# Output projection as three products of rounded parts and rests

**Profile.** How to read it: one execution, slowest core, us unless ns; L and a number is a source line. 1 busy time by engine, 2 the same in 40 slices (tenths; PEclk the granted TensorE clock), 3 DMA queues, 4 the chain that set the end, 5 groups by cost and what they waited for, 6 DMA issues and landing times.

```text
span 439.1 us, 5983 instructions; the slowest of 8 cores (433.2 to 439.1 us)
## 1 busy us (share of the span) xinstructions
PE 374.6 (85%) x1672; PEld 232.1 (53%) x1672; DVE 241.2 (55%) x534; ACT 164.1 (37%) x317; POOL 258.9 (59%) x352
## 2 busy tenths in 40 slices
PE   1288467799979997899899979998999989989975
PEld 1168345576446644664566446645675646644442
DVE  5466278317744775277737752777477745551121
ACT  1413220243334333532353335333645363534411
POOL 4022900237785678457855785578567866665680
PEclk9998877899999999999999999999999999998996
DMA  7700940093009500840085008400830084000011
GB/s 205 215 25 4 233 100 0 14 210 90 1 18 206 114 1 3 194 118 0 10 194 134 2 0 199 114 1 19 188 86 0 0 188 102 1 2 1 0 49 48
DMA packets 17776, 33.89 MB, mean 77 GB/s; under 512 B 4176, under 2 KB 11344, under 8 KB 17744
## 3 DMA queue, kind: packets, MB, share of 16 engines
q1 hardware_dynamic: 17360, 32.47, 30.8%
q0 software_dynamic: 384, 1.05, 1.1%
HBM read 7.22 MB, written 1.05 MB: 19 GB/s over the span
## 4 chain that ended last, share of the span: by engine, by line
PE 48%; POOL 18%; issue 14%; DVE 6%; SPq 5%; ACT 4%; DMA 3%; POOLq 1%; ACTq 0%; DVEq 0%
POOL acc L893 13%; PE y_ps L523 9%; PE g_ps L452 7%; PE m_ps L483 6%; PE st_ps L507 6%; PE st_ps L508 5%; PE g_ps L542 4%; PE g_ps L531 4%; PE g_ps L466 4%; POOL p_sb L878 3%; SPq L937 2%; ACT p_sb L654 2%; POOL rope L869 2%; DMA w_raw<-wqk 1%; PE g_ps L559 1%
## 5 line engine op out<-in xcount | busy, mean ns | idle before, releaser
L893 POOL TENSOR_TENSOR acc<-acc,p_sb 128x512 f32<-128x512 f32 (+3 forms) x160 | 160.0, 1023 | 31.1 <-PE y_ps L523 24.4
L654 ACT ACTIVATE p_sb<-st_ps 128x512 f32<-128x512 f32 (+3 forms) x160 | 71.0, 468 | 151.1 <-POOL acc L893 80.6
L483 PE MATMUL m_ps<-k,q 128*128 128x512 f32 (+1 forms) x192 | 81.4, 439 | 17.1 <-DVE row_max L807 9.9
L803 DVE CUSTOM_DVE_ANT_0 masked<-m_ps,mask_b 128x128 bf16<-128x128 f32 (+3 forms) x128 | 61.3, 487 | 44.5 <-PE m_ps L483 44.5
L507 PE MATMUL st_ps<-q,k 128*128 128x512 f32 (+1 forms) x192 | 70.4, 371 | 9.3 <-ACT p_sb L654 4.3
L483 PEld LDWEIGHTS m_ps<-k,q 128*128 128x128 f32 x192 | 36.9, 193 | 73.9 <-issue 28.8
L523 PE MATMUL y_ps<-p_sb,v 128*64 128x512 f32 (+3 forms) x320 | 68.2, 488 | 7.8 <-ACT p_sb L654 5.1
L508 PE MATMUL st_ps<-q,k 65*128 65x512 f32 (+1 forms) x192 | 66.1, 349 | 0.0
L878 POOL TENSOR_SCALAR_AFFINE_SELECT p_sb<-p_sb 128x128 f32<-128x128 f32 x112 | 35.8, 325 | 43.3 <-ACT p_sb L654 42.6
L807 DVE TENSOR_REDUCE row_max<-m_ps 128x1 f32<-128x512 f32 x64 | 44.0, 688 | 24.1 <-PE m_ps L483 23.0
L507 PEld LDWEIGHTS st_ps<-q,k 128*128 128x128 f32 x192 | 36.3, 189 | 35.3 <-issue 16.1
(11 more groups left out here) (81 smaller groups left out, 486.1 us busy)
## 6 DMA issues: line engine op xcount, KB each, us to landing
q<-parts SPq DMA_DIRECT2D x92, 128.0 KB, 2.4
k<-parts SPq DMA_DIRECT2D x92, 128.0 KB, 2.4
w_raw<-wqk SPq DMA_DIRECT2D x8, 256.0 KB, 3.8
out_acc<-x SPq DMA_DIRECT2D x2, 512.0 KB, 5.3
wo_sb<-wo SPq DMA_DIRECT2D x1, 1024.0 KB, 10.6
wv_raw<-wv SPq DMA_DIRECT2D x4, 256.0 KB, 4.8
out<-out_acc SPq DMA_DIRECT2D x4, 256.0 KB, 2.2
cos_sb<-cos_t SPq DMA_DIRECT2D x1, 512.0 KB, 7.6
```

The source lines that it names most:

```text
L483: mm(m[:, 0:width], q1[s][:, h, P * t:P * t + P], k1[s][:, h, lo:lo + width], start=True, stop=True)\
L654: A(probs(e), st_ps[e.n % 2][:, c0:HALF], ACT.Exp, scale=SCALE).then_inc(exp_done, 1)
L803: ins = nc.vector.tensor_tensor_reduce(out=masked[:, e.idx % 2, 0:width], in0=m_ps[e.idx % 2][:, 0:width], in1=mask_b[:, HALF - width:HALF ...
L893: tt(a, a, probs(e), ALU.add).then_inc(acc_done, 1)
```

**Starting point.**

| what | value |
|---|---|
| time, median of 3 runs | 438.69 us (438.01 to 442.09) |
| span of the profiled execution, slowest core | 439.1 us (8 cores: 433.2 to 439.1) |
| PE busy | 374.6 us (85%) |
| PE weight loads busy | 232.1 us (53%) |
| DVE busy | 241.2 us (55%) |
| ACT busy | 164.1 us (37%) |
| POOL busy | 258.9 us (59%) |
| chain that ended last | PE 48%, POOL 18%, issue 14%, DVE 6%, SP's queue 5%, ACT 4%, DMA 3% |

**Task.**

```python
x = L0_attn_x                                  # (8, 1024, 256)
xn = _layernorm(x)
# attention: 16 heads of 64, rope on q and k, causal softmax
proj = xn @ W_in.T + b_in
att = softmax(where(mask, (q @ k.T) * scale, -inf))
y = (att @ v).transpose(0, 2, 1, 3).reshape(b, t, H * VD)
attn = y @ W_out.T + b_out                     # the output projection
# feed-forward: sigmoid gate times W_v of squared relu, on xn mixed with its previous row
x = x + attn + ffn(xn)
```

**Modification.**

`y` of a half is written to a buffer of 512 columns. ACT copies it, rounded to float32r, into `y_hi`; DVE subtracts that from `y` into `y_lo`. The output weights are split once in the same way into `wo_hi` (ACT) and `wo_lo` (DVE) during the beginning; the raw weights lie in the space of `acc` until then. A job of the projection becomes six float32r matmuls of 256 columns in place of two float32 matmuls (four instructions). The division now waits for the splits of the half before it, in place of the output projection's last addition. The value bias in the `bo` job is read by a broadcast operand, so that its eight DVE copies into `y_sb` go. The DMA scratch size of the program is set to 2048.

```diff
--- before.py
+++ after.py
@@ -85,12 +85,16 @@
         for s, kind in FFN_AT:
             at_step[s].append((kind, dict(f=FFN_BESIDE[u])))
     if has_prev:
+        at_step[0] += [("yhi", dict(half=0, u=pu)), ("ylo", dict(half=0, u=pu))]
         at_step[1] += [("sum", dict(half=1, u=pu)), ("norm", dict(half=1, u=pu))]
+        at_step[2] += [("yhi", dict(half=1, u=pu))]
+        at_step[3] += [("ylo", dict(half=1, u=pu))]
         for k, s in enumerate((4, 5, 9, 10)):
             at_step[s].append(("oproj", dict(k=k, u=pu)))
     if not has_next:
 
         at_step[7] += [("sum", dict(half=0, u=u)), ("norm", dict(half=0, u=u))]
+        at_step[8] += [("yhi", dict(half=0, u=u)), ("ylo", dict(half=0, u=u))]
         at_step[10] += [("oproj", dict(k=k, u=u)) for k in range(2)] + [("store", dict(k=k)) for k in range(2)]
     if has_after_next:
         for half, (first, second, added) in enumerate(((2, 3, 4), (5, 6, 7))):
@@ -155,7 +159,7 @@
     ev += proj(0, 0) + [half_("rope", 0, 0), half_("radd", 0, 0), v(0), half_("hi", 0, 0), half_("lo", 0, 0)]
     ev += proj(1, 0) + [half_("rope", 1, 0), half_("radd", 1, 0), v(1)] + weights_of(1) + [("ffs", dict(f=0)), ("ffx", dict(f=0))]
     ev += [half_("hi", 1, 0), half_("lo", 1, 0), ("operands", dict(u=0))]
-    ev += [v(2), ("bo", {})] + proj(0, 1) + [half_("rope", 0, 1), half_("radd", 0, 1)]
+    ev += [v(2), ("bo", {}), ("wosplit", {})] + proj(0, 1) + [half_("rope", 0, 1), half_("radd", 0, 1)]
     ev += [("ffk", dict(f=0)), ("ffr", dict(f=0))] + mx(0, 6)
     ev += [half_("hi", 0, 1), half_("lo", 0, 1), ("xb", {})]
     ev += proj(1, 1)[:1] + mx(6, 8) + proj(1, 1)[1:] + [half_("rope", 1, 1), half_("radd", 1, 1)] + mx(8, 12)
@@ -171,7 +175,7 @@
     ev = beginning()
     for u in range(NP):
         ev += slot(u)
-    ev += last_values(NP - 1) + [(kind, dict(half=1, u=NP - 1)) for kind in ("sum", "norm")]
+    ev += last_values(NP - 1) + [(kind, dict(half=1, u=NP - 1)) for kind in ("sum", "norm", "yhi", "ylo")]
     for k in range(2, 4):
         ev += [("oproj", dict(k=k, u=NP - 1)), ("store", dict(k=k))]
     return ev
@@ -201,6 +205,9 @@
         "vproj": dict(v_ready=1),
         "sum": dict(ln_sum=1, rec_ready=1),
         "norm": dict(y_ready=1),
+        "yhi": dict(y_hi_ready=1),
+        "ylo": dict(y_lo_ready=1),
+        "wosplit": dict(wo_hi_ready=1, wo_lo_ready=1),
         "oproj": dict(o_added=1),
         "store": dict(stored=16),
         "max": dict(max_scores=1, max_done=1),
@@ -296,7 +303,7 @@
         w_hi, w_lo = (sb(n, [P, CK, 2, P], F32R) for n in ("w_hi", "w_lo"))
         wv_raw = sb("wv_raw", [P, CK, 2 * P])
         wv_hi, wv_lo = (sb(n, [P, CK, 2 * P], F32R) for n in ("wv_hi", "wv_lo"))
-        wo_sb = sb("wo_sb", [P, NP, D])
+        wo_hi, wo_lo = (sb(n, [P, NP, D], F32R) for n in ("wo_hi", "wo_lo"))
         wr_sb, wk_sb, wvf_sb = (sb(n, [P, CK, D]) for n in ("wr_sb", "wk_sb", "wvf_sb"))
         bqk_sb = sb("bqk_sb", [P, NP, 2])
         bv_sb = sb("bv_sb", [P, NP])
@@ -327,7 +334,11 @@
         p_sb = sb("p_sb", [P, P_BUFS, HALF])
         acc = sb("acc", [P, 2, 2, HALF])
         rec = sb("rec", [P, HALF])
-        y_sb = sb("y_sb", [P, T])
+        y_sb = sb("y_sb", [P, HALF])
+        y_hi, y_lo = (sb(n, [P, T], F32R) for n in ("y_hi", "y_lo"))
+
+
+        wo_sb = acc[:, :, :, :].rearrange("p a h (b d) -> p (a h b) d", d=D)
 
 
         xn = p_sb[:, :, :].rearrange("p a (b d) -> p (a b) d", d=D)
...
@@ -421,10 +433,9 @@
             def do_bo(e):
 
                 pe.wait_ge(weights_in, 16 * N_WEIGHTS)
-                pe.wait_ge(bv_ready, 1)
                 g = job(e)
                 for p in range(NP):
-                    ins = mm(g[:, 0:D], y_sb[:, P * p:P * p + P], wo_sb[:, p, :],
+                    ins = mm(g[:, 0:D], bv_sb[:, p:p + 1].broadcast_to([P, P]), wo_sb[:, p, :],
                              start=p == 0, stop=p == NP - 1)
                 done(e, ins)
 
@@ -536,10 +547,12 @@
                 g = job(e)
                 if e.k in (0, 2):
 
-                    pe.wait_ge(y_ready, at_least(2 * (e.counted["o_added"] // 4) + 1 + e.k // 2))
+                    pe.wait_ge(y_lo_ready, at_least(2 * (e.counted["o_added"] // 4) + 1 + e.k // 2))
+                    pe.wait_ge(wo_lo_ready, 1)
                 for k in range(2):
                     t = 2 * e.k + k
-                    ins = mm(g[:, D * k:D * k + D], y_sb[:, P * t:P * t + P], wo_sb[:, e.u, :], start=True, stop=True)
+                    for n, (y, w) in enumerate(((y_hi, wo_hi), (y_hi, wo_lo), (y_lo, wo_hi))):
+                        ins = mm(g[:, D * k:D * k + D], y[:, P * t:P * t + P], w[:, e.u, :], start=n == 0, stop=n == 2)
                 done(e, ins)
 
             def do_ffk(e):
@@ -648,6 +661,10 @@
                 act.wait_ge(qk_done, e.after("qk_done"))
                 if j == 0:
                     act.wait_ge(g_ready, at_least(e.acc_free))
+                    if e.u == 0:
+
+                        act.wait_ge(bo_ready, 1)
+                        act.wait_ge(wo_lo_ready, 1)
                 else:
                     act.wait_ge(pv_done, at_least(e.pv_free))
                     act.wait_ge(acc_done, at_least(e.acc_taken))
@@ -659,11 +676,23 @@
                 act.wait_ge(mrow_ready, e.before("mrow_ready"))
                 A(mrow[:, :], g[0:2 * NT, 0:P], ACT.Copy, scale=-1.0).then_inc(mrow_copied, 1)
 
+            def do_wosplit(e):
+
+                act.wait_ge(weights_in, 16 * N_WEIGHTS)
+                A(wo_hi[:, :, :], wo_sb, ACT.Copy).then_inc(wo_hi_ready, 1)
+
+            def do_yhi(e):
+
+                act.wait_ge(y_ready, e.before("y_ready"))
+                act.wait_ge(o_added, e.before("o_added"))
+                cols = slice(HALF * e.half, HALF * e.half + HALF)
+                A(y_hi[:, cols], y_sb[:, :], ACT.Copy).then_inc(y_hi_ready, 1)
+
             def do_ffs(e):
 
                 t = 1 + FQ * e.f
 
-                act.wait_ge(bv_ready, 1)
+                act.wait_ge(omu_ready, 1)
                 act.wait_ge(relu_ready, e.before("relu_ready"))
                 act.wait_ge(tanh_ready, e.before("tanh_ready"))
                 act.wait_ge(xt_ready, e.before("xt_ready"))
@@ -687,7 +716,7 @@
                 if e.f in FFN_BESIDE.values():
                     do_exptable(e)
 
-            run(act, dict(wv=do_wv, sum=do_sum, exptable=do_exptable, ln=do_ln, xt=do_xt, whi=do_whi, hi=do_hi, vproj=do_vproj, qk=do_qk, mt=do_mt, ffs=do_ffs, ffk=do_ffk, ffr=do_ffr))
+            run(act, dict(wosplit=do_wosplit, yhi=do_yhi, wv=do_wv, sum=do_sum, exptable=do_exptable, ln=do_ln, xt=do_xt, whi=do_whi, hi=do_hi, vproj=do_vproj, qk=do_qk, mt=do_mt, ffs=do_ffs, ffk=do_ffk, ffr=do_ffr))
 
         @block.vector
         def _(dve):
@@ -700,11 +729,7 @@
             def do_spread(e):
 
                 dve.wait_ge(weights_in, 16 * N_WEIGHTS)
-                dve.wait_ge(consts, N_CONSTS)
-                ts(omu_sb[:, :, :], mu_sb[:, :, :], -1.0, 1.0, ALU.mult, ALU.add)
-                for p in range(NP):
-                    ins = ts(y_sb[:, P * p:P * p + P], ones[:, :], bv_sb[:, p:p + 1], None, ALU.mult)
-                ins.then_inc(bv_ready, 1)
+                ts(omu_sb[:, :, :], mu_sb[:, :, :], -1.0, 1.0, ALU.mult, ALU.add).then_inc(omu_ready, 1)
 
             def do_bo(e):
 
@@ -773,8 +798,20 @@
                 dve.wait_ge(rec_ready, e.counted["y_ready"] + 1)
 
                 dve.wait_ge(pv_done, at_least(len(TILES) * (e.counted["y_ready"] // 2) + (8, len(TILES))[e.half]))
-                dve.wait_ge(o_added, e.before("o_added"))
-                tt(y_sb[:, HALF * e.half:HALF * e.half + HALF], y_ps[e.half][:, :], rec[:, :], ALU.mult).then_inc(y_ready, 1)
+                dve.wait_ge(y_hi_ready, e.before("y_hi_ready"))
+                dve.wait_ge(y_lo_ready, e.before("y_lo_ready"))
+                tt(y_sb[:, :], y_ps[e.half][:, :], rec[:, :], ALU.mult).then_inc(y_ready, 1)
+
+            def do_ylo(e):
+
+                dve.wait_ge(y_hi_ready, e.before("y_hi_ready"))
+                cols = slice(HALF * e.half, HALF * e.half + HALF)
+                tt(y_lo[:, cols], y_sb[:, :], y_hi[:, cols].bitcast(F32), ALU.subtract).then_inc(y_lo_ready, 1)
+
+            def do_wosplit(e):
+
+                dve.wait_ge(wo_hi_ready, 1)
+                tt(wo_lo[:, :, :], wo_sb, wo_hi[:, :, :].bitcast(F32), ALU.subtract).then_inc(wo_lo_ready, 1)
 
             def do_oproj(e):
 
@@ -835,7 +872,7 @@
                 dve.wait_ge(ff_gated, e.after("ff_gated"))
                 stt(o, gate[:, :, :], 0.5, o, ALU.mult, ALU.add).then_inc(ff_added, 1)
 
-            run(dve, dict(spread=do_spread, bo=do_bo, ln=do_ln, xt=do_xt, wlo=do_wlo, rope=do_rope, lo=do_lo, norm=do_norm, oproj=do_oproj,
+            run(dve, dict(wosplit=do_wosplit, ylo=do_ylo, spread=do_spread, bo=do_bo, ln=do_ln, xt=do_xt, wlo=do_wlo, rope=do_rope, lo=do_lo, norm=do_norm, oproj=do_oproj,
                           max=do_max, mt=do_mt, ffx=do_ffx, ffv=do_ffv))
 
```

(13 more changed lines are left out.)

**Predicted.** The slots were taken to decide, the PE setting the pace in their first steps and POOL's additions later. Terms: -2.2 + 0.5 (slots) + 0.5 (end) = -1.2 us, giving 437.5 us, 8 in 10 between 433.5 and 441.0.

**After the run.** Change in run time: +0.68%.

The kernel after takes 442.31 us (median of 19 runs), the kernel before 439.27 us in as many: slower by 0.7%, ratio 1.0068 with a 95% interval of 1.0045 to 1.0092. The ratios leave out executions in which one half of the chip ran at a lower clock.

What follows compares the result with a forecast made beforehand.

Steps and rivals of the forecast that it cites:

- The beginning: Before the slots: splitting the output weights costs DVE about 2.6 us and ACT 2 us, hidden, so nothing was counted.
- The price of a job: Output projection: six float32r matmuls take 0.70 us a job against 0.86 us; the last projection gets back 0.9 us.
- Where the job's saving counts: Jobs of steps 4 and 5 save 2.2 us over seven slots; those of steps 9 and 10 are hidden behind POOL.
- The loss to the passes in the slots: In the slots, added ACT roundings and DVE subtractions lie off the chain; DVE's extra traffic costs 0.5 us in all.
- strongest rival: Slot starts: exponentials and row maxima delayed 1 us a slot, smaller scratch holds POOL; 444 us; over 1% slower: 0.12.
- The end: End of run: rounding, subtraction and handovers add 1.4 us, the last projection returns 0.9 us; it grows by 0.5 us.

**Why the prediction was wrong.**

It forecast a small gain, 438.69 to about 437.5 us and 433.5 to 441 us as the range, from shorter matmuls and a little added work. The kernel takes 442.31 us, 0.7% more. The main cause is the added passes over y, ACT's rounding and DVE's subtraction. Without both of them (and with the division waiting as before) the kernel takes 439.03 us, so they cost 3.3 us; the shorter matmuls give back 2.5 us (444.86 us with float32 matmuls and all else kept). Between them they account for less than 1 of the 3.0 us by which the kernel is slower; over 2 us are left, for which the forecast had nothing.

Two terms failed. The time lost to the passes within the slots was put at 0.5 us and was 2.6 us in the traces. The beginning was put at nothing, because DVE was idle in the stretch that was looked at; the weight split ran ahead of that stretch, and in the traces the beginning grew by 2.0 us. How much of that the split makes stays open. Below, a slot is the stretch of one pair of heads, 12 steps and some 42 us, and stretches are medians of eight cores in one traced execution.

**The price of a job: right.** The forecast took 0.16 us less a job and 0.9 us less for the last projection. Measured are 0.16 to 0.17 us less on the chain (0.86 to 0.69 or 0.70 us) and 0.85 us (3.76 to 2.91 us). The Trainium skill, page FP8 and Floating Point Precision, section TensorE Precision Notes, describes a true FP32 matmul as four passes through the array, H*H, H*L, L*H and L*L; by that page the three products leave out the fourth, an estimate of 0.75 of the cost. The trace shows 0.69 / 0.86 = 0.80.

**Where the job's saving counts: near in its sum, by luck.** The forecast counted the first two of the four jobs in each of seven slots as saved, 2.2 us, and took the two of steps 9 and 10 for hidden behind POOL. They are not always hidden: with the passes or without them, step 10 of slots 1 and 3 takes 3.9 us in place of 4.07 us, and in slots 2 and 4 steps 9 and 10 are 0.15 us shorter each. So slots 1 and 3 became 0.45 and 0.52 us shorter, more than the 0.32 us of two jobs, while slots 2 and 4 gave nothing. That the sum comes near is luck: without the passes the slots with the end are 4.0 us shorter than in the kernel before and 3.4 us shorter than in the one with only the smaller scratch (344.55 us), where the forecast had 3.1 us. In slots 2 and 4 the first eleven steps together are 0.7 us shorter and the last step takes it back. It goes from 6.18 to 6.9 us, with both passes over y or without them, and is 6.18 us again with float32 matmuls. The order in which DVE and POOL meet changed. POOL and DVE at the end of slot 2 in the kernel before, core 0 (start us, us):

```profile
212.42 2.48 POOL L893 TENSOR_TENSOR acc<-acc,p_sb 128x384 f32<-128x384 f32 x2
214.86 1.52 POOL L878 TENSOR_SCALAR_AFFINE_SELECT p_sb<-p_sb 128x128 f32<-128x128 f32 x2
```

```profile
212.48 0.95 DVE L813 TENSOR_TENSOR row_max<-row_max,row_max_far 128x8 f32<-128x8 f32 x1
213.36 0.68 DVE L745 TENSOR_TENSOR w_lo<-w_raw,w_hi 128x512 fp32r<-128x512 f32 x1
213.96 2.03 DVE L769 TENSOR_TENSOR parts<-rope,parts 128x1024 fp32r<-128x1024 f32 x1
```

The same in the kernel after:

```profile
213.87 3.30 POOL L930 TENSOR_TENSOR acc<-acc,p_sb 128x384 f32<-128x384 f32 x2
217.12 0.29 POOL L915 TENSOR_SCALAR_AFFINE_SELECT p_sb<-p_sb 128x128 f32<-128x128 f32 x1
```

```profile
213.60 0.17 DVE L850 TENSOR_TENSOR row_max<-row_max,row_max_far 128x8 f32<-128x8 f32 x1
213.68 0.68 DVE L770 TENSOR_TENSOR w_lo<-w_raw,w_hi 128x512 fp32r<-128x512 f32 x1
214.35 1.97 DVE L794 TENSOR_TENSOR parts<-rope,parts 128x1024 fp32r<-128x1024 f32 x1
```

Before, POOL's addition started first, and an 8-column join on DVE took 0.95 us beside it. After, the join was through in 0.17 us, DVE's w_lo subtraction ran ahead of POOL's addition, and POOL's pair took 3.30 us in place of 2.48 us. Those 0.8 us are about the saving that slot 2 doesn't show; that the order alone makes them is read from these rows, and no run set the order by itself. The DVE subtractions read two tensors of SBUF, POOL's additions too. The Trainium skill, page SBUF — State Buffer, section Who interferes with whom, has a DVE instruction with two SBUF inputs contend with a GpSimd instruction that reads SBUF, and says of it: "Issue order, not op shape, decides who blocks." By that rule, the trace agrees, with 0.95 against 0.17 us where POOL was first and 3.30 against 2.48 us where DVE was.

**The loss to the passes in the slots: far too small.** The forecast put down 0.5 us in all, since neither ACT nor DVE carried the chain. Compared with the kernel without both passes, slot 5 loses 1.1 us, slot 6 0.5 us and the steps of slot 7 0.9 us: 2.6 us. In slots 1 to 4 the passes are free. The forecast's own strongest rival had exponentials delayed by 1 us in every slot; that wait is there, but only where ACT or DVE has other work to put behind it. Slot 6's 0.5 us goes with the rounding (39.67 us, 39.71 us without the subtraction, 39.16 us without both) and was not followed further. The others can be seen:

- In slot 5 ACT has feed-forward work as well, and its rounding stands ahead of two exponentials that the PE waits for. Step 1 takes 3.33 us, with the subtraction or without it, and 2.81 us without both passes. ACT and PE in the kernel after, core 2:

```profile
309.01 0.61 ACT L689 ACTIVATE y_hi<-y_sb 128x512 fp32r<-128x512 f32 x1
309.53 0.85 ACT L671 ACTIVATE p_sb<-st_ps 128x384 f32<-128x384 f32 x2
```

```profile
308.43 1.03 PE L534 MATMUL y_ps<-acc,v 128*64 128x512 f32 x4
310.06 0.39 PE L518 MATMUL st_ps<-q,k 128*128 128x256 f32 x1 [0.60 <-ACT p_sb L671]
```

The same without both passes, ACT, then PE, which doesn't wait:

```profile
315.26 0.49 ACT L692 ACTIVATE mixed<-xT,mu_sb 128x256 f32<-128x256 f32 x1
315.66 0.85 ACT L665 ACTIVATE p_sb<-st_ps 128x384 f32<-128x384 f32 x2
```

```profile
315.07 1.03 PE L528 MATMUL y_ps<-acc,v 128*64 128x512 f32 x4
316.18 0.39 PE L512 MATMUL st_ps<-q,k 128*128 128x256 f32 x1
```

- In the same slot DVE's subtraction stands right ahead of the rope, which reads the PSUM bank that the PE's next job waits for. Step 4 takes 5.16 us, and 4.57 us without the subtraction. DVE, then PE:

```profile
315.59 0.68 DVE L809 TENSOR_TENSOR y_lo<-y_sb,y_hi 128x512 fp32r<-128x512 f32 x1
316.19 0.74 DVE L780 SCALAR_TENSOR_TENSOR rope<-g_ps,bqk_sb,sin_sb 128x512 f32<-128x512 f32 x1
```

```profile
317.64 1.99 PE L564 MATMUL g_ps<-mixed,wk_sb 128*128 128x256 f32 x8 [0.31 <-DVE rope L781]
```

Without the subtraction the same job starts with no wait:

```profile
317.94 1.89 PE L562 MATMUL g_ps<-mixed,wk_sb 128*128 128x256 f32 x8
```

- In slot 7 the subtraction meets POOL's additions, which carry the chain there. The subtraction takes 1.79 us where it takes 0.69 us alone, and POOL's two additions beside it 2.97 us; without the subtraction they take 2.52 us. That is 0.45 us, and step 10 is longer by as much (4.91 against 4.46 us). Step 4 loses 0.46 us in the same way. The kernel after, then the one without the subtraction, core 2:

```profile
411.22 2.97 POOL L930 TENSOR_TENSOR acc<-acc,p_sb 128x512 f32<-128x512 f32 x2
...
411.27 1.79 DVE L809 TENSOR_TENSOR y_lo<-y_sb,y_hi 128x512 fp32r<-128x512 f32 x1 [1.16 <-ACT y_hi L689]
```

```profile
410.93 2.52 POOL L925 TENSOR_TENSOR acc<-acc,p_sb 128x512 f32<-128x512 f32 x2
```

**The end: its terms right, its sum too small.** The forecast had 1.4 us more for rounding, subtraction and handovers, and 0.9 us less for the last matmuls, 0.5 us together. Measured are 1.36 us (from 2.15 to 3.51 us between sum and projection) and 0.85 us. But the last step with everything behind it grew by 1.35 us, from 15.84 to 17.19 us. The last softmax sum, four matmuls that the forecast left alone, takes 1.97 us in place of 1.49 us in the median core: in the kernel after all of it or nearly all ran at the lower clock level (1.2 GHz) in every core, before in some cores only. It takes 1.38 us without both passes and 1.42 us with float32 matmuls. The last score also stands 0.36 us further ahead of the sum, as the PE now runs ahead of POOL's additions, which set that stretch and take as long as before. So the last projection's 0.85 us does not shorten the run: with float32 matmuls and all else kept, the same stretch takes 17.14 us.

**The beginning: counted as nothing, and not so.** The forecast put the split of the output weights at 2 us of ACT and 2.6 us of DVE, hidden in the stretch from 45 to 60 us, where DVE was busy 4.5 of 15 us. The sizes are right, 1.91 us and 2.29 us. The place is not: it ran at 39.5 to 47 us, and from 38 to 48 us DVE was busy 7.2 of 10 us in the same core of the kernel before. DVE's subtraction stands right ahead of the rope of the second pair of heads. DVE in the kernel before, then after, core 0:

```profile
41.43 0.42 DVE L712 TENSOR_TENSOR bo_sb<-g_ps,bo_sb 128x256 f32<-128x256 f32 x1
42.29 0.75 DVE L755 SCALAR_TENSOR_TENSOR rope<-g_ps,bqk_sb,sin_sb 128x512 f32<-128x512 f32 x1 [0.44 <-PE g_ps L452]
```

```profile
44.06 0.41 DVE L737 TENSOR_TENSOR bo_sb<-g_ps,bo_sb 128x256 f32<-128x256 f32 x1
44.56 2.29 DVE L814 TENSOR_TENSOR wo_lo<-acc,wo_hi 128x2048 fp32r<-128x2048 f32 x1
46.77 0.74 DVE L780 SCALAR_TENSOR_TENSOR rope<-g_ps,bqk_sb,sin_sb 128x512 f32<-128x512 f32 x1
```

So the rope starts 2.7 us behind the addition in place of 0.9 us. Not all of the beginning's growth is the split: ahead of it in the same core a group of twelve matmuls (the value projection) took 2.94 us in place of 1.65 us, as the clock stood at its lower level from 35 to 39 us. Such a stretch shows in two of eight cores of the kernel before, six of the kernel after, but also in five of the kernel with the smaller scratch alone, which begins slot 0 no later.

In the traces slot 0 begins at 89.24 us in the kernel before and 89.20 us with the smaller scratch alone, at 91.21 us in the kernel after, and between 89.55 and 91.26 us in its five variants. The four kernels with the whole split at its early place begin at 90.81 us in the mean, the one with a late split at 90.09 us, the one without the weights' subtraction at 89.55 us. So in the traces the early place goes with some 0.7 us and the subtraction with some 1.3 us. In the times the late split and the missing subtraction came out 0.5 us better each, by their ratios of 1.0056 against 1.0068. That is inside the intervals, which are too wide to show or to exclude the 0.7 or 1.3 us.

**What stays open.** The traces add up to the measured loss: the mean span of the eight cores grew by 3.1 us, of it 2.0 us before slot 0 and 1.1 us in the slots and the end. What they don't give is a tested cause for the first part: what the split, and what the other edits to the beginning, cost in the time and not only in one traced execution was not isolated. The granted clock differs as well. Over the timed runs the median core's clock averaged 0.965 in the kernel before and with the scratch alone, and 0.959 to 0.961 in the kernel after and its five variants, the one with float32 matmuls among them, so the shorter matmuls alone don't make that difference. In the traced executions the clock stood at its lower level for one stretch within slots 1 to 6 in two of eight cores of the kernel after and in none of the kernel before, and such a slot 6 took 41.2 us against 39.7 us. In the last microseconds four cores of the kernel before came back to 2.4 GHz and none of the kernel after. That this follows from the change was not isolated.

**What to carry to other kernels.**

Work that is added to engines "off the chain" isn't free because their busy share is low: ask what stands behind it in the engine's queue (a bank that the PE waits for, an exponential), slot by slot, and charge it in full where other work joins or at the end of the run. Where POOL set the length of a stretch, as at the end of this run, shorter matmuls gave next to nothing. Replacing the two float32 matmuls of a job by six float32r matmuls saved 0.16 us a job and needed 1.3 us of ACT and DVE work for every two jobs; a better trade, not tried here, would have the parts made once or written by an instruction that runs anyway. Where a cheaper instruction shifts two engines against each other by 0.3 us, look at which of them then meets the other first. And a stretch that was counted as nothing should be looked at in the trace all the same: here it was the second largest loss.

**What the runs showed of the hardware.**

A DVE instruction with two SBUF inputs and a POOL addition slow each other: the subtraction took 1.79 us beside POOL's addition and 0.69 us alone, an 8-column join 0.95 us in place of 0.17 us, and POOL's two additions 2.97 us beside the subtraction and 2.52 us without it. A job of six float32r matmuls of 256 columns took 0.69 to 0.70 us where two float32 matmuls of the same product, four instructions, took 0.86 us, and at the lower clock level 2.91 us for two jobs where the float32 ones took 3.76 us. Slots 0 and 3 repeat to within 0.1 us over the cores of a kernel, so that stretches of the trace tell changes of 0.1 us there; in other slots single cores run over by 0.6 to 2 us, and the time of the slowest of eight cores carries an interval of some 1 us to either side.
